# A fused attention and expert block on one core: VectorE's order in a batch, and item sums handed over in halves

### What is the reference?

```python
h = _layernorm(x, axis=-1) * (1 + ca) + sa
x = x + ga * _L0_attn_ref(h, L0_attn_Wq, L0_attn_Wk, L0_attn_Wv, L0_attn_Wo)
h = _layernorm(x, axis=-1) * (1 + cb) + sb
x = x + gb * _L0_ffn_ref(h, L0_ffn_router_w, L0_ffn_gate_w, L0_ffn_up_w, L0_ffn_down_w)
...
    probs = jax.nn.softmax(x @ router_w.T, axis=-1)
    w = _top_p_weights(probs, TOP_P)
    for e in range(n_exp):
        g = jax.nn.silu(x @ gate_w[e].T)
        u = x @ up_w[e].T
        y = g * u @ down_w[e].T
        out = out + y * w[:, e:e + 1]
```

### What was edited?

VectorE's order in a batch is changed: the sums of group 0 are copied between the two halves of the squares; the normalising of group 1 goes ahead of splitting the heads of tile 3; the copies of queries 2 and 3 go ahead of finishing group 1, which now stands behind the copies of sums 2 and keys 1. ScalarE rounds item 4's rows ahead of the wait for the counts. The counts are made in two functions, the first of them earlier. `output` counts its semaphore for each half of an item; GpSimd scatters each half upon its own count; and in the items by count VectorE does one half of the output ahead of each half of the hidden rows' differences.

```diff
@@ scatter (GpSimd)
-                pool.wait_ge(y_ready, m + 1 + 1)
                 rows = LAST * N if isinstance(m, int) and m < EARLY else T
                 for k in range(S):
+
+                    pool.wait_ge(y_ready, S * m + k + 1 + Y_FREE)
+                    pool.sem_inc(half_made, 1)
                     pool.indirect_dma_start(out_rows[0:rows, :], ...
@@ last_batch_and_first_items (ScalarE)
                 gate(3, 1)
+                round_input(4)
                 act.wait_ge(meta_ready, 1)
                 copy_list(1)
-                round_input(4)
                 round_hidden(3, 0)
@@ body of a batch (VectorE)
-                square_sums(b + 1)
+                square_sums(b + 1, range(2))
                 take_sums(b, 0)
+                square_sums(b + 1, range(2, TT))
                 reciprocal_roots(b + 1)
...
                 take_k(b + 1, 1 - parity, 0)
+                normalise_y(b, 1)
                 split_heads(b + 1, 1 - parity, 3)
-                normalise_y(b, 1)
+                take_q(b + 1, 1 - parity, 2)
                 if end:
                     scale_rows(b - 1)
-                take_q(b + 1, 1 - parity, 2)
-                finish_y(b, parity, 1, normalised=True)
+                take_q(b + 1, 1 - parity, 3)
                 if end:
                     shift_rows(b - 1)
-                take_q(b + 1, 1 - parity, 3)
                 take_sums(b, 2)
                 take_k(b + 1, 1 - parity, 1)
+                finish_y(b, parity, 1, normalised=True)
                 finish_y(b, parity, 2)
@@ count_items (VectorE)
                 step(dve.tensor_copy(count_f[:, :], meta[:, 0, :]))
+
+            def number_items():
+
                 step(dve.tensor_tensor(before_m[:, :, :], tie[:, :, :], ...
@@ output (VectorE)
-                for k in range(S):
+                for k in ks:
...
-                    if last:
-                        weighed.then_inc(last_ready, 1)
-                if not last:
-                    weighed.then_inc(y_ready, 1)
+                    weighed.then_inc(last_ready if last else y_ready, 1)
@@ last_batch_and_first_items (VectorE)
                 places()
+                count_items()
                 split_input(3)
...
                 product(3, 1)
-                count_items()
+                number_items()
                 split_input(4)
@@ body_of_item (VectorE)
                 split_input(m + 1)
+
+                e1, before_walk = (e or EXPERTS0, e == 0) if first else (1 + e, False)
+                output(e1, m - 1, before_walk, ks=(0,))
                 split_hidden(m, 0)
-
-                if first:
-                    output(e or EXPERTS0, m - 1, before_walk=e == 0)
-                else:
-                    output(1 + e, m - 1)
+                output(e1, m - 1, before_walk, ks=(1,))
                 split_hidden(m, 1)
@@ downs (TensorE)
-                    pe.wait_ge(y_ready, m + 1)
+                    pe.wait_ge(y_ready, S * m + Y_FREE)
```

More of the change, by code:

```diff
@@ L252, in adaln_block @@
          w_copied, tiles_listed, in_listed, out_listed, last_listed, last_ps, last_ready, gathered, scattered,
-         y_ready) = sems(
+         y_ready, half_made) = sems(
             "w_rounded w_ready gate_ps up_ps silu_ready a_ready a_rounded a_split down_ps turned sel_hi sel_lo "
-            "w_copied tiles_listed in_listed out_listed last_listed last_ps last_ready gathered scattered y_ready")
+            "w_copied tiles_listed in_listed out_listed last_listed last_ps last_ready gathered scattered y_ready half_made")
         block = ctx.enter_context(nc.Block())
@@ L262, in adaln_block @@
         FREE = 2
+        Y_FREE = 2 * S
         def attention(body):
@@ L825, in _ @@
             for freed, n in ((v_done, 1), (lo_done, 1), (y_sb, 2), (yn_done, G), (logit_done, 2), (a_ready, FREE),
-                             (a_split, FREE), (y_ready, 1)):
+                             (a_split, FREE), (y_ready, Y_FREE)):
                 dve.sem_inc(freed, n)
@@ L917, in scale_x, with square_sums @@
                 dve.tensor_scalar(hT[:, 1, :], psM[:, 1, :], mods[:, 1, 1:2], mods[:, 0, 1:2], ALU.mult, ALU.add).then_inc(hT_done, 1)
-            def square_sums(n):
-                for tt in range(TT):
+            def square_sums(n, tiles=range(TT)):
+                for tt in tiles:
                     dve.wait_ge(qkv_sb, n * TT + tt + 1)
@@ L1337, in split_hidden, with output @@
                                   ALU.subtract).then_inc(a_split, 1)
-            def output(e1, m, before_walk=False, last=False):
+            def output(e1, m, before_walk=False, last=False, ks=range(S)):
                 early = isinstance(m, int) and m < EARLY
```

### What did one profiled run look like?

The page is one execution under the profiler, slowest core; times in us unless marked ns, Lnnn a source line. Parts: engine busy times, 40 slices in busy tenths (PEclk is TensorE's granted clock), DMA queues, the critical chain, the costliest instruction groups (busy, mean ns, idle before and its releaser), DMA issues. The chain is left out here.

```text
span 475.1 us, 10022 instructions
## 1 busy us (share of the span) xinstructions
PE 438.7 (92%) x3466; PEld 328.3 (69%) x3466; DVE 333.2 (70%) x770; ACT 257.9 (54%) x372; POOL 194.1 (41%) x233
## 2 busy tenths in 40 slices
PE   7988889998999899999999899999999999999992
PEld 7453232343444334437998899899899999999992
DVE  3688885698779967688988677484566475756542
ACT  2276889777877788785342354353353353533330
POOL 4142023032002200011535665766656655776755
PEclk8899999999999999999999999999999999999997
DMA  8701307710011002134275368557538565654443
GB/s 257 243 1 53 83 2 88 91 46 1 1 48 44 1 2 90 38 99 135 63 218 117 75 154 207 117 121 171 112 68 210 92 179 124 122 95 102 81 80 45
DMA packets 30785, 46.01 MB, mean 97 GB/s; under 512 B 3588, under 2 KB 22276, under 8 KB 30728
## 3 DMA queue, kind: packets, MB, share of 16 engines
q0 software_dynamic: 11936, 22.50, 26.7%
q1 hardware_dynamic: 18792, 22.77, 14.9%
HBM read 34.44 MB, written 12.93 MB: 100 GB/s over the span
## 5 line engine op out<-in xcount | busy, mean ns | idle before, releaser
L681 ACT ACTIVATE probs<-psS 128x1024 f32<-128x1024 f32 x128 | 123.6, 1033 | 15.2 <-PE psS L1569 15.1
L1812 PE MATMUL psS<-hs_hi,w_hi 128*128 128x256 f32 x400 | 113.2, 283 | 3.7 <-DVE hs_lo L1317 2.2
L1812 PE MATMUL psS<-hs_lo,w_hi 128*128 128x256 f32 x400 | 112.3, 281 | 0.0
L1812 PE MATMUL psS<-hs_hi,w_lo 128*128 128x256 f32 x400 | 112.2, 280 | 0.0
L526 POOL DMA_INDIRECT out<-y_sel,idx_out x44 | 76.9, 1748 | 36.4 <-DVE y_sel L1357 24.9
L1812 PEld LDWEIGHTS psS<-hs_hi,w_hi 128*128 128x128 f32 x400 | 75.3, 188 | 5.1 <-issue 5.1
L1812 PEld LDWEIGHTS psS<-hs_hi,w_lo 128*128 128x128 f32 x400 | 75.3, 188 | 0.0
L1812 PEld LDWEIGHTS psS<-hs_lo,w_hi 128*128 128x128 f32 x400 | 75.3, 188 | 0.0
L512 POOL DMA_INDIRECT h_sel<-h_rows,idx_in x50 | 53.9, 1078 | 42.0 <-DVE sel L1323 17.2
L1672 PE MATMUL psY<-probs,v_aug 128*32 128x512 f32 x512 | 68.2, 605 | 0.0
L740 ACT ACTIVATE silu_g<-psS 128x512 f32<-128x512 f32 x50 | 29.8, 598 | 59.4 <-PE psS L1812 56.2
(11 more groups left out here) (229 smaller groups left out, 688.7 us busy)
## 6 DMA issues: line engine op xcount, KB each, us to landing
w_in<-gateT SPq DMA_DIRECT2D x8, 512.0 KB
w_in<-upT SPq DMA_DIRECT2D x8, 512.0 KB
w_in<-downT SPq DMA_DIRECT2D x8, 512.0 KB
h_rows<-h_nat SPq DMA_DIRECT2D x4, 528.0 KB
x_all<-x SPq DMA_DIRECT2D x4, 512.0 KB, 5.5
h_rows<-mod_table POOLq DMA_DIRECT2D x4, 512.0 KB
out<-x_all SPq DMA_DIRECT2D x4, 512.0 KB, 2.9
mod_rows<-mod_table SPq DMA_DIRECT2D x3, 512.0 KB, 5.3
```

Of the source, the lines that this page charges most:

```text
L681: act.activation(probs[:, gk % 4, 2 * pair:2 * pair + 2, :], psS[:, pair, :, :], ACT.Exp, scale=ATT_SCALE / QK_UNIT ** 2).then_inc(probs_d ...
L1812: mm = pe.matmul(ps[:, i * SW:(i + 1) * SW], w, v[:, k, :], start=at == 0, stop=at == 3 * KC - 1)
```

### How fast was the old version?

| what | before |
|---|---|
| time, median of 3 runs (lowest, highest) | 476.06 us (474.22, 476.64) |
| profiled execution: time, span | 476.7 us, 475.1 us |
| TensorE (PE) busy | 438.7 us, 92% of the span |
| VectorE (DVE) busy | 333.2 us, 70% |
| ScalarE (ACT) busy | 257.9 us, 54% |
| GpSimd (POOL) busy | 194.1 us, 41% |
| attention, 22 to 230 us: PE busy | 190.2 of 208 us |
| first items, 230 to 270 us: PE busy | 37.2 of 40 us |
| items by count, 270 to 473 us: PE busy | 192.5 of 203 us |

### Faster or slower?

The kernel now needs 1.7% less time.

The changed kernel takes 467.48 us (median of 4 runs, 466.28 to 468.46) against 475.17 us of the kernel before (4 runs, 474.22 to 476.64): a ratio of 0.9833, 95% interval 0.9807 to 0.9859.

What follows compares the result with a forecast made beforehand. TensorE, busy 438.7 of 475.1 us, bounds the kernel, so only its waits can be saved. Terms 2.5 + 1.9 + 0.8 + 0.7 make 5.9 us, less some 1.5 lost: 476.1 - 4.4 is 471.7 us, range 468.5 to 474.8.

Steps and rivals of the forecast that it cites:

- Attention: In attention, turn_k waits 3.1 us for VectorE's last query copies; taking queries 2 and 3 earlier gives about 2.5 us back.
- The loss to the next wait: Some 1.5 us of the summed 5.9 us is lost to the next wait, above all in attention behind ScalarE's exponents.
- the forecast's strongest way to a slower kernel: Back-to-back finish_y of groups 1 and 2 delays the next batch's normalised rows, over 2 us in three batches: 478.5 us.
- the first term of the sum: The attention saving: about 2.5 us of 3.1 us back, the rest staying because turned queries may arrive no sooner.
- Item 4: At the first items, rounding item 4's rows ahead of the wait for counts removes most of TensorE's 2.16 us standstill: 1.9 us.
- The first part of the counts: On VectorE, the first part of the counts goes where VectorE waits for ScalarE anyway.
- Gathers: In the items, TensorE waits 2.5 us for gathered rows; scatters starting up to a microsecond sooner save 0.8 us.
- the end: Starting the last-but-one item's scatter after the first sum lets the final scatter go about 0.7 us sooner.
- TensorE's own wait for `a_lo`: At the kernel's end, TensorE's wait for a_lo hardly changes.

### Why was the prediction wrong?

**The main cause.** The kernel went from 475.2 to 467.5 us, by 7.7 us, where 4.4 us had been forecast. VectorE's new order in a batch brings 4.8 us of it: run alone, with all else as before, it took 470.67 us against 475.51. It takes away TensorE's waits for normalised outputs ahead of the turn of query tile 2, for the last query copy ahead of the second turn of keys, and one of 0.6 us at the turn of query tile 1 in batch 0: 5.8 us of waits together. The item changes alone took 472.99 us, the other 2.5 us.

**Attention, forecast at 2.5 us: the step that failed.** The sum counted one wait, TensorE's 3.1 us for VectorE's query copies, and took a part off. That term was right: with only the query copies put ahead, the kernel gained 2.4 us. What failed is that the sum had no other term in attention. TensorE had a second wait, 2.7 us in four turns of queries, which the list of waits puts down to GpSimd's copies of the split heads (`parted`); the prediction put it at nothing without a reason. With normalising alone put ahead of the split, the turn of query tile 2 ran without a wait 0.7 us before the GpSimd copy named in the list had even started: it was VectorE's normalised outputs (`yn`) that TensorE had waited for, in three of the four. In the fourth, in batch 0, the wait went when the copy of group 0's sums moved, which is read from the traces and was not run by itself. Normalising ahead does not show its worth alone: the kernel took 475.96 us against 475.51, since TensorE then waited 1.01 us one turn later, for a query copy that still stood behind the row scaling. With the query copies alone ahead, the second wait stayed at 2.7 us. Of the kernels run only those with the whole order clear all these turns, and attention shrank from 179.2 to 174.1 us.

**The loss to the next wait, forecast at 1.5 us.** This step failed too, and no row had stood behind it. TensorE's waits for ScalarE's exponents are 5.4 us before and after, and the wait for the next batch's normalised rows, which was the forecast's strongest way to a slower kernel, is 2.6 us before and after. Of the 5.8 us of waits that went, 5.0 us came back in the starts of the exponents; the first term of the sum had already set 0.6 us aside.

**Item 4, forecast at 1.9 us.** Rounding item 4's rows sooner, together with the counts in two parts, shortened TensorE's step ahead of item 4 by 1.3 us when run alone, from 2.44 to 1.16 us, and the kernel by 1.4 us (interval 0.3 to 1.9). The term left out that TensorE, once the counts are finished, reads three of them into registers: from the first read to the first matmul of item 4 it took 2.4 us before and 2.6 us in the changed kernel. Before, these reads ended within 0.2 us of the rows, so the wait that the list puts down to the rows was a wait for the reads as well. By these rows the gain came from the counts being finished 1.5 us sooner against TensorE's downs, more than from the rounding; neither was run by itself. The first part of the counts did find its place for nothing, as forecast: in that run no item's rounding up to item 3 lost more than 0.1 us.

**Gathers, forecast at 0.8 us, and the end, 0.7 us.** The waits for gathered rows fell from 2.5 to 0.7 us, but they are a poor measure: with the item part left exactly as before they came to 2.5, 1.6 and 1.0 us in three other kernels. With the halves alone the kernel took 474.85 us against 475.27, which is no change within its interval. One wait, for item 19's rows, is gone in all three traces that have the halves and in none of the five others. The end became 0.4 us shorter, not 0.7: the first half's scatter started earlier, but GpSimd then paused 0.64 us before the second, where it had paused 0.31 us. TensorE's own wait for `a_lo` there hardly changed, as forecast: 1.5 us after, 0.85 and 0.41 us before.

The saving was thus 3.3 us larger than the 4.4 us forecast: 1.5 us for the loss that did not come, 2.3 us more in attention (4.8 for 2.5), 0.9 us less in the items (2.5 for 3.4), and 0.4 us by which the two parts run apart fall short of the whole. The forecast time missed by 0.9 us more, as the kernel before, taken at 476.1 us, came to 475.2 us with its fourth run.

### What carries over to other kernels?

Where an instruction waits for several semaphores, the list can name an event that was not needed, as with GpSimd's copies here: look up every semaphore of that wait in the code, and ask which instruction of a busy engine ends just before the wait does. A wait that is cleared alone can come back one step on, as after normalising alone: find the next wait behind the one that you remove, in the same engine's order, before you put a price on either. And ahead of a data-dependent loop look for the reads of its counts: they can run beside a named wait and hold the engine as long.

### What did the hardware show unasked?

- Four row scalings on VectorE took 2.02 us instead of 1.66 when a 128x512 copy on GpSimd ran beside them, and the copy 0.81 us instead of 0.62. Beside the 128x64 copies the scalings took 1.66 us all the same, but those copies 0.45 to 0.49 us instead of 0.24.
- A read of a count into a register took TensorE's queue 0.31 us as a rule (median of 8) and, at its first, 0.67 us in the changed kernel and 0.48 us in the kernel before, and was neither busy time nor a named wait, but "issue".
- The first 22 us ran at a mean granted clock of 0.84, 0.92 or 1.00 in different executions of the same setup, which moved the first exponent between 32.5 and 30.7 us. Single spans that differ by 2 us are not to be compared without a look at it.
